# Graph-attention layer on 8 cores: four of the first loads issued by ScalarE on a second DMA queue

## The chip, the cores and the metric

One Trainium2 chip, all 8 cores, each with the same program on its own 1,024 of the 8,192 rows. The metric is device time in microseconds (us) of the slowest core; a profiled execution also gives the span from the first to the last instruction of each core.

## What is computed

```
h = x @ W.T                        # x: 8192 x 256, W: 256 x 256
src = h @ a1;  dst = h @ a2
e = leaky_relu(src[:, None] + dst[None, :], negative_slope=0.2)
e = where(adj == 0, -9e15, e)      # adj: 8192 x 8192, int32
x = layernorm(x + softmax(e, axis=1) @ h, axis=-1)
```

All is float32. Each core reads its 1,024 x 8,192 share of `adj` (32 MB), all of `x` (8 MB) and its own rows of `x` twice (as `rows_t`, turned, and as `res`).

## The kernel before

The nodes (columns of `adj`) are worked on in 64 blocks of 128. For each block b, VectorE makes the attention weights `w` (128 x 1024) from `row_ps` (a function of `src`, one value for each row, spread over all partitions), `node_q` (one value for each node) and the block of `adj` (L585; the first block in two halves, L595). TensorE multiplies `w` by the block of scaled `x` and adds up in `acc`: for blocks named in `WHOLE` in full float32 (L780), for the others in three passes over high and low parts (L766), where ScalarE casts `w_hi` and `x_hi` and GpSimd makes `w_lo` (L329) and `x_lo` (L310). GpSimd also multiplies `x` by `dst_vec` (L303) and ScalarE sums that up to `dst` (L468).

Everything starts with a short chain. TensorE runs warm-up products of ones (L848), then multiplies the weights `w_a` (L857, L862) to get `src_vec` and `dst_vec`, then two more warm-ups of 512 columns (L848), then the products that give `row_ps` from `src_vec` and `rows_t` (L759). ScalarE applies an exponential to each half of `row_ps` (L569), VectorE makes the first `w`, and TensorE starts with the 64 blocks. An epilogue at the end divides by the row sums, adds the residual and normalises.

Each engine has its own program in a fixed order, written by hand; semaphores join them. All loads are issued by SyncE, on one queue, in the order of its program: `w_a`; blocks 0 and 1 of `x` (`load_x(sp, 0)`); two halves of `rows_t`; two halves of `adj` block 0 (`adj_block(0)`); blocks 2 and 3 of `x` (`load_x(sp, 1)`); then blocks 1 to 7 of `adj` with pieces of `x` between them, and after that one block of `adj` whenever VectorE has used one of the 8 slots. TensorE's wait for `rows_t` is in `pe_src`:

```
for h in range(HALVES):
    at = slice(h * BANK, (h + 1) * BANK)
    pe.wait_ge(rows_t_loaded[h], 16)
```

A load increments its semaphore by 16 in all, and the waits are for the 16.

Of the kernel before, what the change touches and what calls it, by code (L numbers as in the profile page):

```python
# [48 lines left out]
BANK = ROWS // HALVES  # L49
# [58 lines left out]
def gat_kernel(nc, x_quads, adj, x_rows, x_rows_t, W_a, W_t, out):  # L108
# [3 lines left out]
    with ExitStack() as ctx:  # L112
# [3 lines left out]
        def sem(name):  # L116
            return ctx.enter_context(nc.semaphore(name))
# [53 lines left out]
        first_adj_loaded = sem("first_adj_loaded")  # L171
        adj_loaded = [sem(f"adj_loaded{s}") for s in range(ADJ_SLOTS)]
# [64 lines left out]
        def adj_block(b):  # L237
            return adj_sb[:, b % ADJ_SLOTS, :]
# [5 lines left out]
        def batch(m):  # L244

            return range(BATCH_ENDS[m - 1] if m else 0, BATCH_ENDS[m])
# [118 lines left out]
        def load_adj(sp, b):  # L365
            sp.dma_start(adj_block(b), adj[b]).then_inc(adj_loaded[b % ADJ_SLOTS], 16)

        def load_x(sp, c):
            first, end = X_ENDS[c - 1] if c else 0, X_ENDS[c]
            if end - first < QUAD:  # L370
                source = x_quads[0, :, first:end, :]
            else:
                source = x_quads[first // QUAD:end // QUAD].rearrange("q p b f -> p q (b f)")
            sp.dma_start(x_sb[:, first:end, :], source).then_inc(x_loaded[c], 16)

        def write_out(sp, r):
            for g in range(NORMS):
                part = norm_tiles(g)
                sp.wait_ge(out_ready[g], r + 1)
                sp.dma_start(out_v[:, part, :], res[:, part, :]).then_inc(out_written, 16)  # L380
                if r == 0 and g == 0:

                    sp.wait_ge(flag_ready, 1)
                    flag = sp.value_load(unsafe[0:1, 0:1], min_val=0, max_val=1)
            return flag if r == 0 else None

        @block.sync
        def _(sp):
            sp.dma_start(w_a[:, :, :], W_a.rearrange("(o p) k -> p o k", p=P)).then_inc(weights_loaded, 16)
            load_x(sp, 0)  # L390
            for h in range(HALVES):
                at = slice(h * BANK, (h + 1) * BANK)
                sp.dma_start(rows_t[:, :, at], x_rows_t[h]).then_inc(rows_t_loaded[h], 16)
            for h, loaded in enumerate((first_adj_loaded, adj_loaded[0])):
                at = slice(h * BANK, (h + 1) * BANK)
                sp.dma_start(adj_block(0)[:, at], adj[0][:, at]).then_inc(loaded, 16)
            load_x(sp, 1)
            for b in range(1, ADJ_SLOTS):
                load_adj(sp, b)
                if b in X_AFTER:  # L400
                    load_x(sp, X_AFTER[b])
            for b in range(ADJ_SLOTS, BLOCKS):
                sp.wait_ge(w_ready, b + 1 - ADJ_SLOTS)
                load_adj(sp, b)
                if b in X_AFTER:
                    load_x(sp, X_AFTER[b])
                if b == LAST_LOADS:
                    sp.dma_start(w_t[:, :, :], W_t.rearrange("(k p) o -> p k o", p=P)).then_inc(w_t_loaded, 16)
                    sp.dma_start(res[:, :, :], x_rows_v).then_inc(res_loaded, 16)
            flag = write_out(sp, 0)  # L410
            sp.wait_ge(out_written, 16 * NORMS)
            with sp.If(flag > 0):
                sp.dma_start(res[:, :, :], x_rows_v).then_inc(res_loaded, 16)
                for sweep in (1, 2):
                    for b in range(BLOCKS):

                        if sweep == 1 and b >= ADJ_SLOTS:
                            sp.wait_ge(scanned, b + 1 - ADJ_SLOTS)
                        if sweep == 2:
                            sp.wait_ge(scanned, BLOCKS)  # L420
                            if b >= ADJ_SLOTS:
                                sp.wait_ge(w_ready, BLOCKS + b + 1 - ADJ_SLOTS)
                        load_adj(sp, b)
                write_out(sp, 1)
                sp.wait_ge(out_written, 2 * 16 * NORMS)
# [34 lines left out]
        def act_dst(act, m, part):  # L460

            if m in POOL_DST:
                act.wait_ge(x_dst_pool, POOL_DST.index(m) + 1)
            else:
                act.wait_ge(x_dst_vec, VEC_DST.index(m) + 1)
            for k in part:
                b = batch(m)[k]
                last = nc.scalar.activation(work(m)[:, k, :], work(m)[:, k, :], ACT.Copy, accum_out=dst[:, b:b + 1])  # L468
            if part[-1] == len(batch(m)) - 1:
                last.then_inc(dots_step, 1)  # L470
                act.wait_ge(dots_step, m + 1)
                at = slice(batch(m)[0], batch(m)[-1] + 1)
                nc.scalar.activation(node_q[:, at], dst[:, at], ACT.Exp, bias=log_top[:, 0:1], scale=1.0 - SLOPE)
                nc.scalar.activation(node_v[:, at], dst[:, at], ACT.Exp, scale=SLOPE).then_inc(node_ready, 1)
# [82 lines left out]

        @block.scalar
        def _(act):
            nc.scalar.preload_act_table(ACT.Exp)  # L560
            act.wait_ge(vectors_turned, 1)
            nc.scalar.copy(src_vec[:, :, :], acc[:, 0, 0, 0:2 * FK].rearrange("p (k n) -> p k n", k=FK)
                           ).then_inc(src_vec_ready, 1)
            act.wait_ge(constants_ready, 1)
            act_dst(act, 0, range(len(batch(0))))
            for h in range(HALVES):
                act.wait_ge(src_ready, h + 1)
                at = slice(h * BANK, (h + 1) * BANK)
                nc.scalar.activation(row_ps[:, at], row_ps[:, at], ACT.Exp, bias=log_top[:, 0:1],  # L569
                                     scale=SLOPE - 1.0).then_inc(row_q_ready, 1)  # L570
            act_round(act, 0)
            act.wait_ge(flag_ready, 1)
            flag = act.value_load(unsafe[0:1, 0:1], min_val=0, max_val=1)
            with act.If(flag > 0):
                nc.scalar.preload_act_table(ACT.Exp)
                act.wait_ge(node_v_one, 1)
                act_round(act, 1)
# [331 lines left out]
```

## Time and profile before

| | us |
|---|---|
| median of 3 runs | 220.97 (220.75 to 221.07) |
| the profiled execution, its own time | 220.39 |
| its span, slowest core (0 and 5) | 218.5 |
| TensorE busy on core 0 | 208.6, 95% of the span |

The profiled execution's time is 1.89 us more than its longest span; this lies around the instructions. Its spans on the 8 cores lie between 217.1 and 218.5 us. Columns of the views are told where the rows stand.

### The profile page before, as it was taken

What the parts mean: (1) busy time and instruction counts of PE and PEld (TensorE: products, weight loads), DVE (VectorE), ACT (ScalarE), POOL (GpSimd) and SP (SyncE); (2) the same over time, 40 slices, a digit from 0 to 9 for tenths busy, and PEclk for the clock granted to TensorE, in tenths of its full rate; (3) what the DMA queues carried; (4) which work ended last, traced back from release to release, by engine and by line L of the source; (5) the groups of instructions that cost most, each with busy time, mean ns of one, the idle gap of its engine ahead of it and who ended that gap; (6) DMA issues with size and microseconds to landing.
All of it is one profiled execution on the core that took longest, in us unless ns stands there. A gap on an engine that the chain in (4) does not pass through costs nothing.

```text
span 218.5 us, 2675 instructions; the slowest of 8 cores (217.1 to 218.5 us)
## 1 busy us (share of the span) xinstructions
PE 208.6 (95%) x786; PEld 148.7 (68%) x786; DVE 171.3 (78%) x182; ACT 131.0 (60%) x307; POOL 176.7 (81%) x85
## 2 busy tenths in 40 slices
PE   8999999999999999999999999999999999999940
PEld 6644674765858585867677676858585888888830
DVE  0248899999979696988979696969696999990581
ACT  2236984789667566665748485766575955341370
POOL 0024995999999999999999999999999999970210
PEclk9999999999999999999999999999999999999996
DMA  5899999999999999773748994646455300000033
GB/s 111 243 367 317 340 338 334 340 346 341 283 322 349 323 343 322 239 232 138 208 177 247 247 280 153 220 152 205 180 195 190 100 0 1 0 3 0 0 104 102
DMA packets 14949, 45.86 MB, mean 210 GB/s; under 512 B 1360, under 2 KB 3920, under 8 KB 14928
## 3 DMA queue, kind: packets, MB, share of 16 engines
q1 hardware_dynamic: 14928, 45.62, 64.4%
q14 instruction: 13, 0.11, 0.3%
q8 instruction: 8, 0.13, 0.3%
HBM read 44.57 MB, written 1.05 MB: 209 GB/s over the span
## 4 chain that ended last, share of the span: by engine, by line
PE 80%; POOL 8%; issue 5%; DVE 2%; ACT 2%; DVEq 0%; ACTq 0%; POOLq 0%
PE acc L766 54%; PE acc L780 17%; POOL w_lo L329 4%; PE sum_ps L848 3%; POOL x_work L303 2%; POOL x_lo L310 2%; PE row_ps L759 2%; PE sum_ps L814 1%; ACT res L554 1%; PE acc L862 1%; PE row_ps L814 1%; PE sum_ps L830 1%; PE acc L857 1%; DVE w L585 1%; DVE res L664 0%
## 5 line engine op out<-in xcount | busy, mean ns | idle before, releaser
L329 POOL TENSOR_TENSOR w_lo<-w,w_hi 128x1024 fp32r<-128x1024 f32 x47 | 112.3, 2445 | 3.8 <-ACT w_hi L511 3.7
L585 DVE SCALAR_TENSOR_TENSOR w<-row_ps,node_q,adj_sb 128x1024 f32<-128x1024 f32 x63 | 80.6, 1279 | 20.4 <-PE acc L780 16.9
L619 DVE SCALAR_TENSOR_TENSOR sum_ps<-w,node_v,sum_ps 128x1024 f32<-128x1024 f32 x63 | 80.6, 1280 | 0.3
L511 ACT CAST w_hi<-w 128x1024 fp32r<-128x1024 f32 x48 | 50.1, 1043 | 38.8 <-DVE w L585 32.9
L766 PE MATMUL acc<-w_hi,x_hi 128*128 128x512 f32 x192 | 57.4, 420 | 0.0
L780 PE MATMUL acc<-w,x_whole 128*128 128x512 f32 x128 | 57.3, 592 | 0.0
L766 PE MATMUL acc<-w_lo,x_hi 128*128 128x512 f32 x192 | 51.6, 390 | 0.5 <-POOL w_lo L329 0.5
L766 PE MATMUL acc<-w_hi,x_lo 128*128 128x512 f32 x192 | 51.5, 389 | 0.0
L303 POOL TENSOR_TENSOR x_work<-x_sb,dst_vec 128x1024 f32<-128x1024 f32 (+1 forms) x15 | 35.3, 2355 | 13.9 <-DMA x_sb<-x_quads 13.9
L766 PEld LDWEIGHTS acc<-w_hi,x_hi 128*128 128x128 f32 x192 | 36.0, 188 | 13.2 <-issue 6.7
L780 PEld LDWEIGHTS acc<-w,x_whole 128*128 128x128 f32 x128 | 24.1, 189 | 25.8 <-issue 23.8
L766 PEld LDWEIGHTS acc<-w_lo,x_hi 128*128 128x128 f32 x192 | 35.9, 188 | 8.5 <-POOL w_lo L329 1.1
L766 PEld LDWEIGHTS acc<-w_hi,x_lo 128*128 128x128 f32 x192 | 36.0, 188 | 7.6
L468 ACT ACTIVATE x_work<-x_work 128x256 f32<-128x256 f32 x64 | 26.0, 407 | 16.7 <-POOL x_work L303 13.1
L310 POOL TENSOR_TENSOR x_lo<-x_work,x_hi 128x768 fp32r<-128x768 f32 (+3 forms) x16 | 30.2, 1886 | 2.6 <-ACT x_hi L497 2.6
L490 ACT ACTIVATE x_work<-x_sb,node_v 128x256 f32<-128x256 f32 x47 | 20.4, 498 | 0.1
L497 ACT CAST x_hi<-x_work 128x768 fp32r<-128x768 f32 (+3 forms) x16 | 13.3, 832 | 6.0 <-PE acc L780 4.0
L468 ACT ACTIVATION_READ_ACCUMULATOR x_work<-x_work 128x1 f32 x64 | 11.9, 186 | 0.0
L441 POOL TENSOR_TENSOR res<-res,divided 128x256 f32<-128x256 f32 x3 | 2.2, 729 | 11.7 <-ACT divided L548 11.7
L848 PE MATMUL sum_ps<-ones 128*128 128x256 f32 (+1 forms) x12 | 6.7, 730 | 1.1 <-DVE log_top L710 1.1
L529 ACT COPY w<-acc 128x1024 f32<-128x1024 f32 x2 | 2.0, 1012 | 7.7 <-PE acc L766 7.7
L490 ACT ACTIVATE x_whole<-x_sb,node_v 128x256 f32<-128x256 f32 x13 | 6.3, 496 | 0.0
(56 smaller groups left out, 74.5 us busy)
## 6 DMA issues: line engine op xcount, KB each, us to landing
adj_sb<-adj SPq DMA_DIRECT2D x63, 512.0 KB, 10.2
x_sb<-x_quads SPq DMA_DIRECT2D x6, 1024.0 KB, 15.9
x_sb<-x_quads SPq DMA_DIRECT2D x3, 512.0 KB, 14.5
rows_t<-x_rows_t SPq DMA_DIRECT2D x2, 512.0 KB, 7.9
res<-x_rows SPq DMA_DIRECT2D x1, 1024.0 KB, 10.6
out<-res SPq DMA_DIRECT2D x4, 256.0 KB, 3.1
x_sb<-x_quads SPq DMA_DIRECT2D x2, 256.0 KB, 7.1
adj_sb<-adj SPq DMA_DIRECT2D x2, 256.0 KB, 9.8
```

What stands on the lines that cost most here:

```text
L303: ops.tensor_tensor(work(m), x_blocks(m), dst_vec[:, :].unsqueeze(1).broadcast_to([P, len(batch(m)), F]), ALU.mult).then_inc(made, 1)
L310: nc.gpsimd.tensor_tensor(x_place(x_lo, m), part_work(m), x_place(x_hi, m).bitcast(F32), ALU.subtract).then_inc(x_lo_ready, 1)
L329: ops.tensor_tensor(w_lo[:, b % RING, :], w[:, b % RING, :], w_hi[:, b % RING, :].bitcast(F32), ALU.subtract).then_inc(made, 1)
L468: last = nc.scalar.activation(work(m)[:, k, :], work(m)[:, k, :], ACT.Copy, accum_out=dst[:, b:b + 1])
L490: last = nc.scalar.activation(to, x_sb[:, b, :], ACT.Copy, scale=node_v[:, b:b + 1])
L497: nc.scalar.copy(x_place(x_hi, m), part_work(m)).then_inc(x_hi_ready, 1)
L511: nc.scalar.copy(w_hi[:, b % RING, :], w[:, b % RING, :]).then_inc(hi_ready, 1)
L585: nc.vector.scalar_tensor_tensor(w[:, b % RING, :], row_ps[:, :], node_q[:, b:b + 1], adj_block(b).bitcast(U32), ALU.max, ALU.min).then_in ...
L619: made = nc.vector.scalar_tensor_tensor(sum_ps[:, :], w[:, b % RING, :], v, sum_ps[:, :], ALU.mult, ALU.add)
L766: last = nc.tensor.matmul(acc[:, h, f, :], x_part[:, b % X_RING, f * P:(f + 1) * P], w_part[:, b % RING, h * BANK:(h + 1) * BANK], start=F ...
L780: last = nc.tensor.matmul(acc[:, h, f, :], x_whole[:, WHOLE.index(b) % WHOLE_SLOTS, f * P:(f + 1) * P], w[:, b % RING, h * BANK:(h + 1) * ...
L848: nc.tensor.matmul(sum_ps[:, 0:n], ones[:, :], ones[:, 0:1].to_broadcast([P, n]), start=True, stop=True)
```

## The change

ScalarE issues three loads at the start of its program, before it loads its function table: blocks 0 and 1 of `x`, and the two halves of `adj` block 0. They go on ScalarE's own DMA queue. SyncE no longer issues them, and its other loads move up. Waits, sizes and destinations stay as they were. The number of loads in all is the same.

```diff
         @block.sync
         def _(sp):
             sp.dma_start(w_a[:, :, :], W_a.rearrange("(o p) k -> p o k", p=P)).then_inc(weights_loaded, 16)
-            load_x(sp, 0)
             for h in range(HALVES):
                 at = slice(h * BANK, (h + 1) * BANK)
                 sp.dma_start(rows_t[:, :, at], x_rows_t[h]).then_inc(rows_t_loaded[h], 16)
-            for h, loaded in enumerate((first_adj_loaded, adj_loaded[0])):
-                at = slice(h * BANK, (h + 1) * BANK)
-                sp.dma_start(adj_block(0)[:, at], adj[0][:, at]).then_inc(loaded, 16)
             load_x(sp, 1)
         @block.scalar
         def _(act):
+            load_x(act, 0)
+            for h, loaded in enumerate((first_adj_loaded, adj_loaded[0])):
+                at = slice(h * BANK, (h + 1) * BANK)
+                act.dma_start(adj_block(0)[:, at], adj[0][:, at]).then_inc(loaded, 16)
             nc.scalar.preload_act_table(ACT.Exp)
```

SyncE's program at its start, as the difference of the two kernels (a row is a line, what it does, and the shape; x2 is two of them):

```order
@@ -1,7 +1,5 @@
 L387 UNCONDITIONAL_BRANCH
 L389 DMA w_a<-W_a 128x2x258
-L374 DMA x_sb<-x_quads 128x512
-L393 DMA rows_t<-x_rows_t 128x2x512 x2
-L396 DMA adj_sb<-adj 128x512 x2
+L392 DMA rows_t<-x_rows_t 128x2x512 x2
 L374 DMA x_sb<-x_quads 128x512
 L366 DMA adj_sb<-adj 128x1024 x2
```

Three loads have left SyncE; `rows_t` now stands right behind `w_a`.

ScalarE's program at its start, before the change:

```order
0 L558 UNCONDITIONAL_BRANCH
1 L560 ACT_TABLE_LOAD
2 L562 COPY src_vec<-acc 128x4
3 L468 ACTIVATE x_work,dst<-x_work 128x256 x2
4 L473 ACTIVATE node_q<-dst,log_top 128x2
```

and with it:

```order
0 L554 UNCONDITIONAL_BRANCH
1 L374 DMA x_sb<-x_quads 128x512
2 L559 DMA adj_sb<-adj 128x512 x2
3 L560 ACT_TABLE_LOAD
4 L562 COPY src_vec<-acc 128x4
5 L464 ACTIVATE x_work,dst<-x_work 128x256 x2
```

Three issues stand ahead of the table load; nothing else has moved on ScalarE, and TensorE's and VectorE's programs are the same as before.

## Rows read from the trace of the kernel before

**Rows 1.** The page: busy us of each engine, share of the span, instructions.
```profile
PE 208.6 (95%) x786; PEld 148.7 (68%) x786; DVE 171.3 (78%) x182; ACT 131.0 (60%) x307; POOL 176.7 (81%) x85
```

**Rows 2.** Span and granted TensorE clock by core.
```profile
core 0: 218.5 us, clock 0.992
...
core 5: 218.5 us, clock 0.980
core 6: 218.4 us, clock 0.993
```

**Rows 3.** Core 0, TensorE in time: start, us, work, [idle before it, what ended it].
```profile
8.06 2.94 PE L848 MATMUL sum_ps<-ones 128*128 128x512 f32 x4
10.85 3.59 PE L759 MATMUL row_ps<-rows_t,src_vec 128*128 128x512 f32 x8
...
45.18 1.19 PE L766 MATMUL acc<-w_lo,x_hi 128*128 128x512 f32 x4 [0.54 <-POOL w_lo L329]
```

**Rows 4.** Core 5, TensorE in time.
```profile
6.45 1.88 PE L848 MATMUL sum_ps<-ones 128*128 128x512 f32 x4
10.39 5.37 PE L759 MATMUL row_ps<-rows_t,src_vec 128*128 128x512 f32 x8 [2.06 <-DMA rows_t<-x_rows_t]
15.59 1.88 PE L780 MATMUL acc<-w,x_whole 128*128 128x512 f32 x4
```

**Rows 5.** Core 5 by stretch: TensorE busy, granted clock, DMA share, GB/s.
```profile
9.00:10.00 1.00, 0.00 (x0) 1.00 0.70 195
10.00:11.00 1.00, 0.61 (x2) 1.00 0.95 358
...
12.00:13.00 1.00, 1.00 (x3) 0.50 1.06 395
```

**Rows 6.** Core 1, TensorE in time.
```profile
9.31 3.67 PE L759 MATMUL row_ps<-rows_t,src_vec 128*128 128x512 f32 x8 [0.66 <-DMA rows_t<-x_rows_t]
13.75 7.11 PE L780 MATMUL acc<-w,x_whole 128*128 128x512 f32 x16 [0.77 <-DVE w L595]
```

**Rows 7.** Core 6, TensorE in time, at 45 us.
```profile
45.10 1.21 PE L766 MATMUL acc<-w_lo,x_hi 128*128 128x512 f32 x4 [0.23 <-POOL w_lo L329]
```

**Rows 8.** Core 7, TensorE in time, at 45 us.
```profile
45.66 1.20 PE L766 MATMUL acc<-w_lo,x_hi 128*128 128x512 f32 x4 [0.90 <-POOL w_lo L329]
```

**Rows 9.** Core 0, DMA issues of SyncE in time: start, us, what, count.
```profile
0.74 0.45 SPq L389 DMA_DIRECT2D w_a<-W_a  x1
1.26 0.44 SPq L374 DMA_DIRECT2D x_sb<-x_quads  x1
1.74 1.31 SPq L393 DMA_DIRECT2D rows_t<-x_rows_t  x2
3.10 1.38 SPq L396 DMA_DIRECT2D adj_sb<-adj  x2
```

**Rows 10.** Core 0, stretches: TensorE busy, granted clock, DMA share, GB/s.
```profile
4.00:5.00 1.00, 1.00 (x6) 1.00 0.27 43
5.00:6.00 1.00, 1.00 (x6) 1.00 0.80 78
...
7.00:8.00 1.00, 1.00 (x3) 1.00 0.91 285
```

**Rows 11.** Core 5, the loads of `rows_t`, from issue to landing.
```profile
DMA to landing us min/median/max: 8.5/8.8/9.1
```

**Rows 12.** Core 0, the loads of `rows_t`, from issue to landing.
```profile
DMA to landing us min/median/max: 7.7/7.9/8.2
```

**Rows 13.** Core 0, the load of `w_a`: KB, us to landing.
```profile
w_a<-W_a SPq DMA_DIRECT2D x1, 258.0 KB, 2.8
```

**Rows 14.** Core 0, weight loads and ScalarE in time, at the start.
```profile
4.22 2.04 PEld L857 LDWEIGHTS acc<-w_a 128*128 128x128 f32 x8
...
6.39 0.16 ACT L562 COPY src_vec<-acc 128x4 f32<-128x4 f32 x1 [4.37 <-PE acc L857]
```

**Rows 15.** Core 0, VectorE in time.
```profile
23.95 1.28 DVE L585 SCALAR_TENSOR_TENSOR w<-row_ps,node_q,adj_sb 128x1024 f32<-128x1024 f32 x1 [0.64 <-DMA adj_sb<-adj]
```

## The prediction, made before the changed kernel ran

> **What bounds the kernel now.** I read the page first: TensorE is busy 208.6 us, 95% of the span [rows 1]. The changed loads all land in the first 15 us, so the question is only whether they move the moment at which TensorE starts with the blocks, and whether it later has an idle gap that they could close. Next I read the spans by core, since the slowest of eight is the time: 218.5 on cores 0 and 5, 218.4 on core 6 [rows 2]. The slowest place is thus shared by cores that got there in different ways, and TensorE in time shows how.
>
> On core 0 TensorE has no idle time between its warm-ups, the products for `row_ps` at 10.85 and the blocks [rows 3]: `rows_t` had landed. Its one gap is 0.54 us at 45 us, where it waits for GpSimd's `w_lo`. Cores 6 and 7 look the same, with gaps of 0.23 and 0.90 [rows 7, 8]. Behind that gap stands a chain that in part follows the loads: VectorE waited 0.64 us for a block of `adj` at 23.95 [rows 15]. On these cores earlier loads can gain at most the gap.
>
> Core 5 is another matter. Its warm-ups were quicker (1.88 us for four instructions where core 0 took 2.94), it was through at 8.33 and then waited 2.06 us for `rows_t`, until 10.39 [rows 3, 4]. The granted clock was still 1.00 in that idle stretch but 0.50 at 12 to 13 us, which is 1.2 instead of 2.4 GHz [rows 5]; its eight `row_ps` products took 5.37 us where core 0's took 3.59, and its blocks began at 15.59 [rows 3, 4]. After that I find no idle time of TensorE before the epilogue. So on core 5 the landing of the first half of `rows_t` is on the path that sets the end, one for one. Core 1 was also early and waited 0.66 us for `rows_t`, but lost another 0.77 waiting for the first `w` [rows 6].
>
> **The change part by part.**
>
> *Issuing.* ScalarE gets three issues. SyncE took 0.44 us for one of 256 KB and 1.38 for two [rows 9], so 1.82 us, and the table load moves from 0.74 to about 2.6. ScalarE has nothing else to do until 6.39 on core 0, having idled 4.37 us [rows 14]. Cost 0. If an issue cost it twice as much, it would still be covered; without cover it would be 1.82. On SyncE `rows_t` is issued 0.48 us earlier, at 1.26 instead of 1.74 [rows 9], and all that comes behind `adj` block 0 is issued 1.82 us earlier. Those later issues already ran ahead of the transfers, so I count nothing for them.
>
> The Trainium skill, DMA: Bandwidth & Descriptors, section "Issuing engines are not separate DMA queues", says that DMAs issued by different engines run on the same 16 DMA engines and interleave, and that issuing from several saves only the issue time. By that rule the sum would be 0. The DMA share of 0.91 at 7 us bears it out [rows 10]; no row here has two load queues at once.
>
> *What shares the path with rows_t.* Before, `w_a` and 256 KB of `x` came ahead of `rows_t`, and `adj` block 0 behind it. Now `x` goes beside `w_a`, and the 2 x 256 KB of `adj` beside the first 512 KB of `rows_t`. If the two queues are served by turns, those 512 KB must pass too before the first half of `rows_t` is in: 524,288 B at the 285 GB/s of 7 to 8 us [rows 10] is 1.84 us. If all of `adj` were to wait behind it, it would be 0. Both are bounds; I take the full 1.84, since `adj` is issued at about 1.2 us, before the second half of `rows_t`.
>
> The same page, section "Queues, rings and completion order", says that each DMA engine serves its queue rows in turn, packet by packet, which would give the full 1.84.
>
> *What comes back.* First, the 0.48 us of earlier issue (bounds 0 and 0.48; I take it whole). Second, there is a hole: from 4 to 6 us only 43 and 78 GB/s moved, against 285 later [rows 10]. What was missing, 242 + 207 KB, is worth 449 KB / 285 GB/s = 1.57 us. If the hole comes from one queue waiting for something of its own, a second queue fills it; if it belongs to the memory or to the engines, it stays. Bounds 0 and 1.57; nothing in the profile decides it (the DMA share of 0.80 with 78 GB/s at 5 us says the engines were held by slow packets, the 0.27 at 4 us says that they had none), so I take the middle, 0.78.
>
> *Sum for core 5.* 1.84 - 0.48 - 0.78 = 0.58 us later: 10.2 (issue at 1.74 plus 8.5 [rows 9, 11]) becomes 10.8, and TensorE's start moves from 10.39 to 10.97. Nothing absorbs that. Core 5's span is 219.1.
>
> *Sum for core 0 and the like.* `rows_t` has to be there shortly before 10.85. On core 0 the first half lands now at 1.74 + 7.7 = 9.4 [rows 9, 12]; plus 0.58 it is in by about 10.0. No loss. A loss up to 0.54 would also be eaten by the gap at 45 us, as VectorE's wait at 23.95 is set by loads. A gain there, up to 0.54, doesn't show, as core 5 is later.
>
> *The first `adj` and the first `x` earlier.* On core 1 the 0.77 us wait should go. Core 0 has no such wait [rows 3], so nothing. The second piece of `x`, for GpSimd, has the same bytes ahead of it as before.
>
> *w_a.* It now shares with `x`. It landed at about 3.5 (0.74 + 2.8 [rows 9, 13]) and is first used at 4.22 [rows 14], so it has 0.7 to spare. Sharing with 256 KB costs at most 262,144 B / 285 GB/s = 0.92, thus 0.2 late at worst; bounds 0 and 0.2, I take 0.
>
> In all: the profiled execution goes from 220.39 to 220.97. It was 0.58 below the median of the runs, 220.97, so the forecast on the runs' scale is 220.97 + 0.55 = **221.5 us** (+0.25%).
>
> **The rivals.**
>
> 1. *Full sharing, hole unfilled:* +1.84 - 0.48 = +1.36 on core 5, where core 0 would lose about 0.3 (9.4 + 1.36 = 10.8, against some 10.4 at which the wait must be over) and its gap eats that: 222.3. For it: serving by turns is plain, and the hole seems to be made in part of slow packets. Against it: the hole has a stretch with a DMA share of 0.27, which a second queue should fill in part. Chance 0.13.
>
> 2. *Nothing on the path moves* (the skill's rule above; by rows: what sharing costs, filling and the earlier issue give back, or the first wait of the slowest core is not `rows_t` in most runs): within 0.44 of 220.97, say 221.0. For it: core 0 doesn't wait for `rows_t` at all, and has the same span as core 5 [rows 2, 3]. Chance 0.38.
>
> 3. *The other side, rows_t earlier:* `rows_t` stands right behind `w_a`. If the hole was what `x` did to the queue behind it, `rows_t` lands over 1 us earlier: core 5 then waits under 1 us, keeps its clock (3.59 instead of 5.37, -1.78), and is no longer the slowest. The loads of `adj` come over a microsecond earlier too, and the gaps of 0.54, 0.23 and 0.90 close [rows 3, 7, 8]. Core 6 sets the time then, at 218.4 - 0.23 = 218.2: -0.33, or 220.6. It decides from the point where 1.84 is met by more than 1.84 of filling and issue. This is a floor too, since TensorE has no more idle time to give. Chance 0.12.
>
> 4. *w_a late, and the clock with it:* if `w_a` comes later than 4.9, TensorE idles in its warm-up. The rise of the clock, which on core 5 came before 6.45 and on core 0 during the second warm-up (1.88 against 2.94), could come later; eight products at 5.37 instead of 3.59 cost 1.8: 222.8. Against it: 0.7 to spare. Chance 0.04.
>
> **How the numbers follow.** The forecast, rows_t later by 0.45 to 0.9 us on the slowest core, has 0.33. Slower by over 0.2% (0.44 us, about what a measurement of this kernel can tell from no change) is that with rivals 1 and 4: 0.50. Within 0.2%: rival 2 and most of rival 3's 220.6: 0.38 + 0.03 = 0.41. Faster: rival 3 beyond its middle, when no core has a gap left and core 6's share was larger: 0.09. The range from 220.5 (just below rival 3's value) to 222.5 (above rival 1) leaves out rival 4 and the ends of the bounds. The likeliest case alone: 221.3 to 221.9.
>
> **What would show it.** The new queue has three loads, and ScalarE's first copy is where it was. In the windows from 4 to 6 us the GB/s tell how much of the hole is filled. `rows_t`, counted from its issue, lands later than 8.5 us on core 5, and the early cores' idle time before L759 grows; the 0.77 us wait for the first `w` is gone. If `rows_t` lands earlier, the sum fails at the sharing or the filling. If it lands later and the time stays, the step that fails is that an early core like core 5 sets the time. If TensorE idles before L857, it was `w_a`.

## The result, and the profile after

Over four runs of each, the changed kernel took 223.31 us (median; 222.10 to 223.83) and the kernel before 220.86 us (220.07 to 221.07). The ratio is 1.0106, with a 95% interval of 1.0075 to 1.0138: slower by about 2.4 us, where the forecast said 0.55 and its range ended at 222.5. The direction was right and the size was not. (The loads that were moved are three; the two blocks of `x`, counted as two in the title, are one load.) The profile says at once that the size comes from another place than the one the sum was about.

The spans by core come first, as they did for the kernel before [rows 2]. The other six lie between 218.0 and 220.1 us.

```profile
core 6: 221.5 us, clock 0.972
core 7: 216.6 us, clock 0.993
```

Core 6 sets the time in this execution (core 2 in two of the other three). It was at 218.4 before [rows 2], so it lost 3.1 us. Core 7 went the other way: at 216.6 it is shorter than any core of the profiled kernel before (217.1). The page's busy times are those of before, TensorE's to the tenth and the others within 0.4 us [rows 1]; what has changed is in the slices. The first line is the busy time of each engine, the second TensorE's busy share in 40 slices, the third the granted clock in the same slices.

```profile
PE 208.6 (94%) x786; PEld 148.7 (67%) x786; DVE 170.9 (77%) x182; ACT 130.8 (59%) x307; POOL 176.4 (80%) x85
PE   6499999999999999999999999999999999999950
PEclk9769999999999999999999999999999999999995
```

The second slice, from 5.5 to 11 us, is 4 instead of 9. The chain that ended last tells what is there. Its start on core 6: start, us, what.

```profile
0.74 7.92 DMA w_a<-W_a
...
8.71 1.86 PE acc L857 x8
...
15.37 3.43 PE row_ps L759 x8
...
18.83 1.52 PE acc L780 x3
```

The chain doesn't begin with a warm-up product and doesn't pass through `rows_t`. It begins with the load of `w_a`, which took 7.92 us where it took 2.8 on core 0 before [rows 13]. TensorE in time on the slowest core, on core 0 and on core 7 shows how long it stood still for that (in brackets, the idle time and what ended it). Core 6:

```profile
8.71 1.86 PE L857 MATMUL acc<-w_a 128*128 128x2 f32 x8 [3.98 <-DMA w_a<-W_a]
...
12.28 3.09 PE L848 MATMUL sum_ps<-ones 128*128 128x512 f32 x4
15.21 3.59 PE L759 MATMUL row_ps<-rows_t,src_vec 128*128 128x512 f32 x8
```

Core 0:

```profile
7.64 1.86 PE L857 MATMUL acc<-w_a 128*128 128x2 f32 x8 [2.78 <-DMA w_a<-W_a]
```

Core 7:

```profile
5.90 1.05 PE L857 MATMUL acc<-w_a 128*128 128x2 f32 x8 [1.05 <-DMA w_a<-W_a]
...
10.63 3.67 PE L759 MATMUL row_ps<-rows_t,src_vec 128*128 128x512 f32 x8 [0.98 <-DMA rows_t<-x_rows_t]
```

No core waited for `w_a` before. Now all eight do: 2.78, 1.60, 2.04, 2.77, 1.80, 2.54, 3.98 and 1.05 us on cores 0 to 7. The order of these waits is nearly the order of the spans: core 7 with the shortest wait is the shortest, core 6 with the longest is the longest. A wait is not lost one for one on each of them: on core 7 the products behind it (L857, L862, L848) took 1.05, 1.11 and 1.88 us, where before they took 1.71, 2.05 and 3.08, and its blocks began at 14.32, where before they began at 14.59.

On core 6, which sets the time, the loss can be followed with four more rows. The kernel before, core 6, TensorE in time:

```profile
14.71 7.11 PE L780 MATMUL acc<-w,x_whole 128*128 128x512 f32 x16
...
60.52 3.59 PE L780 MATMUL acc<-w,x_whole 128*128 128x512 f32 x8
```

The changed kernel, core 6, the same instructions:

```profile
18.83 3.67 PE L780 MATMUL acc<-w,x_whole 128*128 128x512 f32 x8
...
64.04 3.59 PE L780 MATMUL acc<-w,x_whole 128*128 128x512 f32 x8
```

The blocks start 4.12 us later (18.83 - 14.71), of which 3.98 is the wait for `w_a`. By 60 us 0.6 has been given back (64.04 - 60.52 = 3.52): the gap of 0.23 at 45 us [rows 7] is gone, as are those of 0.54 and 0.90 on cores 0 and 7 [rows 3, 8]; the other 0.4 was not traced. From there to the last products the distance stays (they begin at 212.64 and 209.13), and the span differs by 3.1.

Why the load is late is read from the stretches of core 6. First the kernel before: TensorE busy, granted clock, DMA share, GB/s.

```profile
2.00:3.00 1.00, 1.00 (x4) 1.00 0.93 237
3.00:4.00 1.00, 1.00 (x4) 1.00 1.44 235
4.00:5.00 1.00, 1.00 (x6) 1.00 0.21 33
5.00:6.00 1.00, 1.00 (x6) 1.00 0.83 223
6.00:7.00 1.00, 1.00 (x4) 1.00 0.78 272
```

The same core with the change:

```profile
2.00:3.00 1.00, 1.00 (x4) 1.00 0.46 72
3.00:4.00 1.00, 1.00 (x4) 1.00 0.99 147
4.00:5.00 1.00, 0.73 (x3) 1.00 0.61 130
5.00:6.00 1.00, 0.00 (x0) 1.00 0.79 124
6.00:7.00 1.00, 0.00 (x0) 1.00 0.74 140
7.00:8.00 1.00, 0.00 (x0) 0.94 0.53 169
8.00:9.00 1.00, 0.29 (x2) 0.50 0.94 307
```

Before, `w_a` and then most of the first `x` went through from 2 to 4 us at some 236 GB/s (`w_a` landed at 3.74), and the slow stretch (33 GB/s) came behind them, where nothing was urgent. Now every stretch from 2 to 7 us is slow, 613 KB in all where 1000 KB moved before. Whose bytes they are is told by the packets of each queue (queue, packets, MB, share of the 16 DMA engines; q1 is SyncE's queue, q10 ScalarE's). With the change, core 6, from 2 to 3 us:

```profile
q10 hardware_dynamic: 35, 0.07, 45.9%
```

and from 3 to 6 us:

```profile
q1 hardware_dynamic: 200, 0.20, 39.1%
q10 hardware_dynamic: 112, 0.20, 40.5%
```

`w_a` was issued at 0.74, as the first load of ScalarE was, and until 3 us not one packet of it moved; before, 0.21 MB of SyncE's queue had moved by 2.8 us. From 3 us on it shared with ScalarE's `x` and `adj`. `rows_t` was no part of that until the end: by 7 us SyncE's queue had moved 0.25 MB, which is less than `w_a` alone. The clock falls to 0.50, which is 1.2 GHz, once TensorE has stood idle. On this core that cost nothing beside the idle time: L848 took 3.20 us before and 3.09 now, and `row_ps` 3.60 and 3.59.

### The profile page after: what moved, and what is told of

Its sections match the earlier page's. It is cut to its first block, busy times and chain, and to the rows that moved or that the text cites. A ratio compares the mean times of both kernels' runs of the same rounds, so it can differ in the third digit from the quotient of the medians.

```text
span 221.5 us, 2675 instructions; the slowest of 8 cores (216.6 to 221.5 us)
## 1 busy us (share of the span) xinstructions
PE 208.6 (94%) x786; PEld 148.7 (67%) x786; DVE 170.9 (77%) x182; ACT 130.8 (59%) x307; POOL 176.4 (80%) x85
## 2 busy tenths in 40 slices
DMA packets 14948, 45.85 MB, mean 207 GB/s; under 512 B 1360, under 2 KB 3920, under 8 KB 14928
## 3 DMA queue, kind: packets, MB, share of 16 engines
HBM read 44.57 MB, written 1.05 MB: 206 GB/s over the span
## 4 chain that ended last, share of the span: by engine, by line
PE 91%; DMA 4%; DVE 1%; ACT 1%; issue 0%; DVEq 0%; ACTq 0%
PE acc L766 59%; PE acc L780 25%; DMA w_a<-W_a 4%; PE row_ps L759 2%; PE sum_ps L848 1%; PE sum_ps L814 1%; ACT res L550 1%; PE acc L862 1%; PE acc L857 1%; PE row_ps L814 1%; PE sum_ps L830 1%; DVE res L664 0%; DVE bn L692 0%; DVE res L655 0%; ACT divided L544 0%; DVE std L649 0%
## 5 line engine op out<-in xcount | busy, mean ns | idle before, releaser
L303 POOL TENSOR_TENSOR x_work<-x_sb,dst_vec 128x1024 f32<-128x1024 f32 (+1 forms) x15 | 35.8, 2383 | 15.8 <-DMA x_sb<-x_quads 15.8
L464 ACT ACTIVATE x_work<-x_work 128x256 f32<-128x256 f32 x64 | 26.0, 407 | 13.6 <-POOL x_work L303 10.4
L848 PE MATMUL sum_ps<-ones 128*128 128x256 f32 (+1 forms) x12 | 6.7, 731 | 1.1 <-DVE log_top L710 1.1
```

The lines of the kernel that those rows point to most:

```text
L303: ops.tensor_tensor(work(m), x_blocks(m), dst_vec[:, :].unsqueeze(1).broadcast_to([P, len(batch(m)), F]), ALU.mult).then_inc(made, 1)
L848: nc.tensor.matmul(sum_ps[:, 0:n], ones[:, :], ones[:, 0:1].to_broadcast([P, n]), start=True, stop=True)
```

## The experiments

Unless an edit says "from the kernel before", it is made to the changed kernel. Each kernel computes all of the reference. Ratios are to the kernel before on the same chip, with 95% intervals (e1 to e4 shared a chip, as did e5, e6, e8 and e9, then e7 and e10 to e12, and e13 and e14); "idle before L857" is the time that TensorE stood still for `w_a`, over the eight cores, in the profiled execution.

| Kernel | What is different | Ratio | Idle before L857, us |
|---|---|---|---|
| e1 | table load ahead of ScalarE's loads | 1.0107 [1.0082, 1.0133] | 1.24 to 3.79 |
| e2 | only `x` on ScalarE | 1.0074 [1.0052, 1.0097] | 0.42 to 3.04 |
| e3 | only `adj` on ScalarE | 1.0089 [1.0062, 1.0116] | 1.30 to 3.23 |
| e4 | ScalarE's loads after `w_a` has landed | 1.0168 [1.0096, 1.0240] | none |
| e5 | one queue, `x` ahead of `w_a` | 1.0056 [1.0038, 1.0075] | 0.91 to 3.32 |
| e6 | ScalarE's loads after VectorE's constants | 1.0036 [1.0009, 1.0064] | 0 on four cores, 1.38 to 2.23 on four |
| e7 | only `w_a` on ScalarE | 1.0134 [1.0094, 1.0174] | 0 to 3.27 |
| e8 | one queue, `rows_t` half 0 ahead of `x` | 1.0003 [0.9984, 1.0021] | none |
| e9 | `adj` block 4 on ScalarE, later | 1.0025 [1.0006, 1.0043] | none |
| e10 | one queue, nothing issued until `w_a` is in | 1.0095 [1.0065, 1.0124] | none |
| e11 | the change again | 1.0128 [1.0094, 1.0162] | 1.28 to 3.85 |
| e12 | one queue, 128 KB more ahead of `w_a` | 1.0052 [1.0036, 1.0068] | 0.22 to 2.15 |
| e13 | the change, ScalarE's loads after one warm-up product | 0.9989 [0.9966, 1.0012] | none |
| e14 | as e13, but only `adj` on ScalarE | 1.0052 [1.0024, 1.0080] | none |

**Is it ScalarE's order, `x` or `adj`? (e1, e2, e3)** The three share one chip with e4. e1 moves the table load ahead of the loads:

```diff
+            nc.scalar.preload_act_table(ACT.Exp)
             load_x(act, 0)
...
-            nc.scalar.preload_act_table(ACT.Exp)
```

> ScalarE loads its function table first (1.28 us) and then issues the same three loads, so they come about 1.3 us behind the issue of w_a instead of at the same moment. Theory A (served by turns: w_a is late because it has to share the DMA engines, packet by packet, with the 768 KB that ScalarE issued beside it): w_a's packets need until about 3.2 us in the kernel before, the new loads' packets now start at about 3.0, so w_a lands at 3.5 to 4.5, TensorE hardly idles before L857, and the time comes back to 220.5 to 221.5. Theory B (a second queue in use slows every transfer of the start, whatever its order): w_a still lands at 5 or later, and the time is 222 or more. My old forecast's term (rows_t shares with adj) is then all that is left: rows_t lands 0.6 us later than before, 221.4.

It came out as the change does, and for a reason that ScalarE's rows on core 5 show (start, us, what; ACTq is ScalarE's issuing of DMAs, ACT its instructions).

```profile
0.74 1.28 ACT L556 ACT_TABLE_LOAD   x1 [0.74 <-PEq L902]
0.77 0.43 ACTq L374 DMA_DIRECT2D x_sb<-x_quads  x1
```

The issue runs at 0.77, while the table load runs from 0.74 to 2.02. So e1 did not delay the loads and is in effect a repeat of the change; it says nothing about a delay. It does say something of the order: on core 1, for one, all 30 packets that had moved by 2.5 us were `w_a`'s, `w_a` landed at 8.2 all the same, and the loss was there in full. That `w_a` is late only because ScalarE's load got in ahead of it is thus ruled out. e2 leaves only `x` on ScalarE, e3 only `adj`:

```diff
 # e2
             load_x(act, 0)
-            for h, loaded in enumerate((first_adj_loaded, adj_loaded[0])):
...
 # e3
-            load_x(act, 0)
             for h, loaded in enumerate((first_adj_loaded, adj_loaded[0])):
```

In both, what is taken off ScalarE stands on SyncE again where the kernel before has it.

> ScalarE issues only blocks 0 and 1 of x (256 KB); both halves of adj block 0 are back on SyncE behind rows_t. Theory A: w_a shares with 256 KB instead of 768 KB, so it is late by about a third to a half of what it is with all three (landing at 4.5 to 5.5 instead of 5.9 to 8.7): 221.5 to 222.5. Theory B: as late as with all three, 223.3.

> ScalarE issues only the two halves of adj block 0 (512 KB); x is back on SyncE behind w_a. Theory A: w_a shares with 512 KB, so it lands later than with x alone, at 5 to 7: 222.5 to 223. If instead what counts is that both queues read a thing at the same moment from their first packet on, the time is that of x alone.

e2 on core 6 and e3 on core 0, TensorE in time:

```profile
7.63 1.87 PE L857 MATMUL acc<-w_a 128*128 128x2 f32 x8 [3.04 <-DMA w_a<-W_a]
```

```profile
7.86 1.87 PE L857 MATMUL acc<-w_a 128*128 128x2 f32 x8 [3.00 <-DMA w_a<-W_a]
```

Either part alone makes `w_a` about 3 us late on the worst core and gives most of the loss, more than the first expectation's third to a half. The 256 KB of `x` are enough, and so are 512 KB of `adj` issued at the same time. The two losses do not add up: whatever stands beside `w_a` spoils it.

**Is it the second queue, or what is beside `w_a`? (e5, e7, e12)** e5 and e12 keep a single queue; e7 puts `w_a` by itself on the second. All three are made from the kernel before.

```diff
 # e5
+            load_x(sp, 0)
             sp.dma_start(w_a[:, :, :], ...).then_inc(weights_loaded, 16)
-            load_x(sp, 0)
 # e12
+            sp.dma_start(pad[:, :], x_quads[1, :, 0, :]).then_inc(pad_loaded, 16)
             sp.dma_start(w_a[:, :, :], ...).then_inc(weights_loaded, 16)
 # e7: in ScalarE's program, and gone from SyncE's
+            act.dma_start(w_a[:, :, :], ...).then_inc(weights_loaded, 16)
             nc.scalar.preload_act_table(ACT.Exp)
```

> One queue only, as in the kernel before, but SyncE issues blocks 0 and 1 of x (256 KB) ahead of w_a. The same bytes come before the end of w_a as in the run with x alone on ScalarE, in the worst order. Theory A (w_a is late because of the bytes that share with it): as late as there, landing 5.2 to 7.8, and 222.8. Theory B (two queues with work at the same time move less in total than one): w_a lands 1.3 us later than before (0.5 of issue, 0.8 of 256 KB at some 330 GB/s), at 4.6 to 5.3, TensorE idles 0.1 to 0.8 us, 221.2 to 221.8.

> w_a alone is issued by ScalarE on the second queue; SyncE starts with blocks 0 and 1 of x and goes on as before. Theory D (new, from the run with x ahead of w_a on one queue: the transfers of this program have a slow stretch from about 3 to 5.5 us, and w_a lands in time only if nothing else takes the fast microsecond before it; which queue it is on doesn't matter): w_a shares its start with x and lands at 5 to 8, TensorE idles 1 to 3 us before L857, 1.0 to 2.4 us slower than before. Theory E (only a load on SyncE's queue is late when both start, since ScalarE's is served first): w_a lands at 3.5 to 4.5 and the time is that of before or better.

> One queue as before, with an additional load of 128 KB (one block of x into a buffer that nobody reads) ahead of w_a: half of what stood ahead of it in the run with x before w_a. Theory D: part of w_a's packets fall into the slow stretch, so it lands between 4.0 and 6.5, later than 128 KB at 285 GB/s (0.46) and the issue (0.5) say, and the time is 0.3 to 1.2 us above before. If the bytes alone counted: w_a at 4.5 to 5, and at most 0.4 us slower.

The loads of `w_a` by the DMA lists (KB, us from issue to landing): e5 on core 3, e7 on core 3, e12 on core 4.

```profile
w_a<-W_a SPq DMA_DIRECT2D x1, 258.0 KB, 6.9
```

```profile
w_a<-W_a ACTq DMA_DIRECT2D x1, 258.0 KB, 7.3
```

```profile
w_a<-W_a SPq DMA_DIRECT2D x1, 258.0 KB, 5.8
```

e5 has no second queue at all and `w_a` lands at 8.1 (issued at 1.20, plus 6.9) on its worst core, nearly as late as in the change (8.66). e7 has `w_a` on a queue of its own, and on its worst core it lands at 8.0, while on core 6 TensorE did not wait at all. With half the extra bytes ahead (e12) the worst is 7.0 (1.2 + 5.8) and the worst wait 2.15 us instead of 3.32. So the harm needs no second queue; it is enough that something moves ahead of `w_a` or beside it, and the second queue is one way to put it there.

What the harm is counted in, these runs leave open. 128 KB ahead cost 0.52%, and 256 KB 0.56% on one queue and 0.74% from the other; the intervals of the three overlap. The 128 KB of e12 are 144 packets more (15092 in all, where e5 has 14948), and the 256 KB of `x` are 144 packets too (e2's q10), so bytes and packets are not told apart. e7 cost more than e5 (their intervals lie apart) with waits of the same size; its profiled execution was the fastest of its four, 222.13 us where the median was 223.18, so its waits may be too small a picture. e11 ran beside e7 and e12 as their measure:

> The changed kernel itself, unaltered, to have it beside the others of this chip: 1.0075 to 1.0138 of the kernel before, w_a landing at 5.9 or later on most cores.

It repeated the loss at 1.0128. (The 128 KB that e12 loads ahead of `w_a` are used by nothing.)

**Does holding the second queue back cure it? (e4, e6, e13, e14)** The same three loads, issued later by ScalarE:

```diff
 # e4
+            nc.scalar.preload_act_table(ACT.Exp)
+            act.wait_ge(weights_loaded, 16)
             load_x(act, 0)
 # e6
+            act.wait_ge(constants_ready, 1)
             load_x(act, 0)
 # e13
+            act.wait_ge(warmed, 1)
             load_x(act, 0)
...
-                pe_warm(WARM_UPS, F)
+                pe_warm(1, F).then_inc(warmed, 1)
+                pe_warm(WARM_UPS - 1, F)
```

> ScalarE waits until w_a has landed before it issues the three loads (at about 3.6 us). w_a has the DMA engines for itself, as before. Theory A and B agree that TensorE doesn't idle before L857. What is left is the forecast's own term: rows_t and adj by turns, x late. If that term (+0.58 on a core that waits for rows_t) is right, 221.3 to 221.8; x lands at about 7 to 8 and delays x_work a little without a cost. If taking x out of rows_t's way is worth more, 220.5 to 221.0.

> The changed kernel, but ScalarE waits for the constants (set by VectorE at about 1.0 us) before it issues the three loads, so they come 0.3 us later and SyncE's w_a is surely issued first. Theory C (w_a is late because x got into the descriptor generator first): w_a's packets start at 1.5 us again, it lands at 4 to 5, and the time falls to 221 to 222. Theory B: w_a starts first, but the two queues still overlap and move less together; w_a lands at 5 to 6.5, and the time is 222 to 223.

> The changed kernel, but ScalarE waits for the end of TensorE's first warm-up product (about 2.0 us) before it issues the three loads. If w_a's lateness is the whole of the loss: w_a lands at 3.5 to 4.5, TensorE doesn't idle before L857, and the time is 220.0 to 221.0 on the scale of 220.9 before (ratio 0.996 to 1.001), since the gaps at 45 us are closed too. If the second queue costs by itself (rows_t or x late): w_a is on time, TensorE idles before L759 or VectorE before its first w, and the ratio is over 1.002.

e4 cured the wait for `w_a` and was the slowest kernel of all. Core 0: the issue in time, the DMA list's row, and TensorE in time.

```profile
3.59 0.38 ACTq L374 DMA_DIRECT2D x_sb<-x_quads  x1
```

```profile
x_sb<-x_quads ACTq DMA_DIRECT2D x1, 256.0 KB, 10.0
```

```profile
18.05 9.98 PE L781 MATMUL acc<-w,x_whole 128*128 128x512 f32 x16 [3.61 <-DVE w L596]
```

Issued at 3.59, `x` landed only at 13.6. The packets of the two queues up to 8 us tell that it hardly moved before that, while what SyncE had issued did; up to 7.6 us not one packet of it had moved.

```profile
q1 hardware_dynamic: 821, 1.33, 68.7%
q10 hardware_dynamic: 11, 0.02, 1.0%
```

The first `w` then was late by 3.61 us. e6 issues at 1.05, only 0.31 us later than the change, and was in between: on four cores `w_a` was on time, on four it was not. On core 0 it landed at 6.0 and TensorE waited 1.56 us, though by 5.6 us ScalarE's queue had moved only this:

```profile
q10 hardware_dynamic: 67, 0.14, 19.3%
```

At 285 GB/s those 0.14 MB would be 0.5 us, and `w_a` was 2.5 us later than the 3.5 of before: the bytes beside it do not give the price. On a core where `w_a` was on time (core 5) the wait moved to `rows_t`:

```profile
11.91 5.07 PE L760 MATMUL row_ps<-rows_t,src_vec 128*128 128x512 f32 x8 [3.69 <-DMA rows_t<-x_rows_t]
```

e13 found the point between. Its slowest core, 2: ScalarE's issue, the load of `w_a`, TensorE in time.

```profile
2.33 0.38 ACTq L375 DMA_DIRECT2D x_sb<-x_quads  x1
```

```profile
w_a<-W_a SPq DMA_DIRECT2D x1, 258.0 KB, 3.4
```

```profile
4.65 1.33 PE L861 MATMUL acc<-w_a 128*128 128x2 f32 x8
...
11.83 1.98 PE L761 MATMUL row_ps<-rows_t,src_vec 128*128 128x512 f32 x4 [1.43 <-DMA rows_t<-x_rows_t]
```

With ScalarE's first issue at 2.33 instead of 0.74, the same loads on the same queues, `w_a` is in at 4.1 (0.74 + 3.4), no core waits for it, and the ratio is 0.9989 [0.9966, 1.0012]. The whole loss of the change is gone. This is the experiment that decides: it undoes only the time of the issue. The packets moved later still: by 6.6 us on this core SyncE's queue had moved 0.84 MB and ScalarE's none, so `w_a` had nothing beside it. Waits for the second half of `rows_t` (1.43 us here) and for the first `w` (1.46 here, 1.25 on core 0) have come in their place.

e14 holds only `adj` back in the same way, with `x` on SyncE again:

```diff
+            act.wait_ge(warmed, 1)
-            load_x(act, 0)
             for h, loaded in enumerate((first_adj_loaded, adj_loaded[0])):
```

> w_a, x and rows_t on SyncE as before; ScalarE issues only the two halves of adj block 0, after the first warm-up product (2.0 us). w_a on time in both theories; adj block 0 by turns with rows_t: by the forecast's term rows_t comes up to 1.8 us later and the ratio is 1.001 to 1.005; if the fuller use of the DMA engines gives that back, 0.996 to 1.001.

Core 4 of e14:

```profile
11.85 5.29 PE L761 MATMUL row_ps<-rows_t,src_vec 128*128 128x512 f32 x8 [3.44 <-DMA rows_t<-x_rows_t]
```

Here `w_a` is on time, and it is `rows_t` that shares with `adj`: every core waits for it, 0.36 to 3.44 us, and on four cores the eight `row_ps` products took 5.29 to 5.37 us. The ratio is 1.0052. This comes near to the mechanism that the forecast's sum was made for, alone, but for the earlier issue: with `x` on SyncE again `rows_t` is issued at 1.74, as before. Without its 0.48 the sum is 1.84 - 0.78 = 1.06 us, or 222.0, and 220.97 x 1.0052 is 222.1. The terms do not come out as well as the time: counted from its issue, the first half of `rows_t` landed 1.5 to 3.4 us later than before on the eight cores.

**Is there something to gain from order or from a second queue elsewhere? (e8, e9, e10)** From the kernel before:

```diff
 # e8
             for h in range(HALVES):
                 ...
                 sp.dma_start(rows_t[:, :, at], x_rows_t[h]).then_inc(rows_t_loaded[h], 16)
+                if h == 0:
+                    load_x(sp, 0)
 # e9: SyncE leaves out block 4; ScalarE, after its copy of src_vec:
+            load_adj(act, 4)
 # e10
             sp.dma_start(w_a[:, :, :], ...).then_inc(weights_loaded, 16)
+            sp.wait_ge(weights_loaded, 16)
```

> One queue only; SyncE issues w_a, the first half of rows_t, x blocks 0 and 1, the second half of rows_t, and then as before. The first half of rows_t lands some 0.8 to 1.3 us earlier (6.9 to 9.3), so a core like core 5 waits less for it; x lands at 7 to 9, with the copy of dst_vec at 7 to 8.7, and its use may start 0.5 us late, which nothing waits for (node_q is needed at 13.5). If the wait for rows_t sets the slowest core in most executions, 220.0 to 220.7. If not, 220.9.

> One queue at the start, as in the kernel before; only block 4 of adj (512 KB) is issued by ScalarE, after its copy of src_vec at about 6.5 us. Nothing at the start changes (w_a at 3.5 to 4, TensorE on time). Theory B: from the moment at which ScalarE's queue has packets until it has none, both queues together move 120 to 240 GB/s, where the kernel before moves 330 to 430 at 12 to 16 us, so block 4 and all that overlaps with it land later; the blocks of adj then come late for VectorE, and TensorE gets gaps before 45 us: 221 to 223. Theory A: the total rate stays at 330 or more, and the time is that of before or a little better.

> One queue; SyncE issues w_a and waits until it has landed (3.5 us) before it issues anything else. Asks what the slow stretch hangs on. If it is tied to time (about 3 to 5.5 us after the start, whatever is sent): from 5.5 us on, x and rows_t flow at 280 or more and are complete 1.0 to 1.5 us later than before, 0.3 to 1.3 us slower. If it hangs on the loads behind the first 256 KB (their first packets): a stretch of under 100 GB/s follows again when x starts, at about 5 to 7 us, and everything is 2 us or more late.

e8 got the first half of `rows_t` in at 6.4 to 9.2 us and gained nothing: on three cores the wait moved to the second half, here core 4:

```profile
11.53 1.98 PE L760 MATMUL row_ps<-rows_t,src_vec 128*128 128x512 f32 x4 [1.74 <-DMA rows_t<-x_rows_t]
```

e9 has two queues moving at once at 12 to 15 us. Core 0, busy share of the five engines, then granted clock, DMA share and GB/s:

```profile
12.00:13.00 1.00, 1.00 (x4) 0.48 (x3) 0.00 (x0) 0.46 (x1) 0.00 (x0) 1.00 1.04 418
```

418 GB/s, and 361 and 338 in the next two microseconds, where core 0 before had 422, 422 and 385. With two queues 9% less was moved in these three, on core 6 too; nothing like the slow stretches of the start. But block 4 took its share from the loads that were needed earlier: VectorE waited 1.75 us for a block of `adj` on core 0, where its longest such wait before was 0.64 [rows 15], and the ratio is 1.0025. Here too the second queue was slow to start: block 4 was issued at 6.40, and by 10.8 us none of its packets had moved.

e10 asks whether the slow stretch at 4 to 6 us hangs on the time. Core 0, the same columns:

```profile
3.50:4.50 1.00, 1.00 (x4) 0.82 (x3) 0.00 (x0) 0.00 (x0) 0.00 (x0) 1.00 0.11 12
4.50:5.50 1.00, 1.00 (x10) 0.91 (x9) 0.00 (x0) 0.00 (x0) 0.00 (x0) 1.00 0.74 236
5.50:6.50 1.00, 1.00 (x7) 0.90 (x7) 0.00 (x0) 0.16 (x1) 0.00 (x0) 1.00 0.45 80
6.50:7.50 1.00, 1.00 (x4) 0.50 (x3) 0.84 (x2) 0.00 (x0) 0.00 (x0) 1.00 1.08 274
```

With the rest of the loads issued from 3.47 on, `x` flowed at 236 GB/s at 4.5 to 5.5 us, where the kernel before had its hole [rows 10], and the dip (80 GB/s) came a microsecond later. It moves with the loads and does not hang on the time alone. What makes it, no run here shows. The waiting itself cost TensorE up to 2.39 us for `rows_t`, and 1.0095.

## Why the prediction was wrong

- **The step that failed is the term for `w_a`.** It stood as "Sharing with 256 KB costs at most 262,144 B / 285 GB/s = 0.92, thus 0.2 late at worst; bounds 0 and 0.2, I take 0". Measured: 1.05 to 3.98 us late at TensorE, on all cores. Both factors were off. *The bytes:* I counted `x` alone. On core 6, 985 KB moved from 2.0 us until `w_a` was in at 8.66 (the seven stretches above, the last in part), 720 of them not its own: `x`, the `adj` that ScalarE issued at 1.20, and from 7 us on some of `rows_t`. e3 shows that `adj` alone is enough. *The rate:* I took 285 GB/s from 7 to 8 us [rows 10], when it was 72 to 169 in the stretches where it mattered. 720 KB at 285 GB/s would be 2.5 us, `w_a` in at about 6.0 and 1.3 us late; the rest of the 3.98, the larger part, is the rate and the late start. The row for 4 to 5 us, 43 GB/s [rows 10], was in front of me. I used it as room to fill, and did not ask what happens to a load that is pushed into it.
- **Rival 4** ("w_a late, and the clock with it", 0.04, 222.8) named the mechanism, and the time was 0.5 us from the measured one, which is luck: its arithmetic was not what happened. It priced a clock that rises late, and the granted clock is 1.00 on core 0 from 4 to 8 us [rows 10]; it let the clock cost 1.8 in `row_ps` on the slowest core, which took 3.59, and counted nothing for the idle time itself, which was 3.98.
- **`rows_t` later: true, and hidden.** On core 5 its loads took 10.4, 10.7 and 11.1 us from issue to landing (least, median, most) instead of 8.5, 8.8 and 9.1 [rows 11]. But TensorE came later too, and only cores 1 and 7 had to wait for it, 0.45 and 0.98 us. With `w_a` out of the way (e14) the term showed, at +0.52%. The sum without its 0.48 of earlier issue gives +0.48%, with a landing only 1.06 us later where 1.5 to 3.4 were measured; so that the times agree is in part luck.
- **Issuing on ScalarE: right.** Its issues took 0.43 and 0.93 us, the table load came at 2.16 instead of the 2.6 forecast, and ScalarE then idled 7.17 us for TensorE. On SyncE the next load was issued 1.84 us earlier (2.68 instead of 4.52 on core 0), near the 1.82 that I gave all of them, but the one behind it only 0.77 (4.51 instead of 5.28), as the issue between took 1.78 us instead of 0.71.
- **The hole is half filled: wrong.** From 4 to 6 us core 6 moved 256 KB before (33 + 223) and 254 now (130 + 124), and 2 to 4 us lost 253 KB (472 to 219). The slow stretch has spread forward; nothing of it was filled. The Trainium skill, DMA: Bandwidth & Descriptors, section "Issuing engines are not separate DMA queues", says that issuing from several engines saves issue time alone. e9 agrees, where two queues moved 9% less than one and not more. e13 and the change differ only in when the second engine issues, so the cost lies in that moment.
- **An early core like core 5 sets the time: no longer.** Core 6, with the latest `w_a`, does in the profiled execution.
- **Earlier blocks close the gaps at 45 us: right** (rival 3), and on core 7, where `w_a` was only 1.05 us late and the blocks began no later than before, its 0.90 is a part of what took the span from 218.3 to 216.6. The time is that of the slowest core, so it counted for nothing. The 0.77 us wait for the first `w` on core 1 is gone too, as forecast.
- **Two slips:** the sum of 0.58 was added as 0.55, and under rival 1 core 0 would lose 0.4 (10.8 against 10.4) and not 0.3. Nothing hangs on them.

Open are what makes the slow stretch, what keeps the packets of a second queue back for four microseconds (e4, e9, e13), why e7 costs more than e5, and why e13, with `w_a` in time and the gap at 45 us gone on its slowest core, is not measurably faster. Its profile has new waits of 1.43 and 1.46 us on that core, which would account for it; no run takes these away.

## What to carry to other kernels

A load that the first product waits for, with 0.7 us to spare, should have nothing beside it: list every load whose issue falls before its landing, on any queue, and price them at the rate of that very stretch and not of a later one; their bytes alone tell too little, as e6 shows. Moving loads to a second queue moves them forward in time, and the ones that were first pay for it. If a second queue is wanted, hold its first issue back until the urgent load is moving, and no longer: here 1.6 us of delay turned +1.06% into no difference, and 2.9 us of delay cost 1.7%.

## What the runs showed of the hardware

- From 2 to 4 us some 236 GB/s moved on core 6, which is the 258 KB load and most of the next, and 33 in the microsecond behind (43 on core 0, with 78 in the next [rows 10]). With 128 KB ahead of it, the 258 KB load landed at up to 7.0 us instead of 4.0 at most.
- ScalarE's DMA issue does not wait for its table load: in e1 it was issued at 0.77, 0.03 us after the start of a load of 1.28 us.
- A DMA issued on a second queue when the first has several issued waits long for its first packet. Issued at 3.59 (e4), 2.33 (e13) and 6.40 (e9), it had moved none by 7.6, 6.6 and 10.8 us. The Trainium skill, DMA: Bandwidth & Descriptors, section "Queues, rings and completion order", says that each DMA engine serves its queue rows in turn, packet by packet. From 3 to 6 us of the change on core 6 both queues moved, 0.20 MB each, which agrees. By that rule alone e4's load would have moved as soon as it was issued, and the measured delay of 4 us decides.
- The granted clock did not follow the length of TensorE's idle time: it stayed at 1.00 on core 0 after 2.78 us, and was 0.50 at 9 to 12 us on core 1 after 1.60, and from 8 to 14 us on core 6 after 3.98.
